# Row loads on ScalarE's queue, appends 1.25 steps apart, and FIRST_MOE from 92 to 80 in a graph layer with a mixture of experts

## What was changed

`FIRST_MOE` goes from 92 to 80. The eight appends of a node tile are placed at `45 + 10 i + 1.25 e` steps after the pair's beat, where they were at `47 + 16 i + 2 e`. `load_rows` becomes a function that takes the engine; for the tiles of all pairs but the last two, ScalarE issues it at the same place of its own order (eight steps ahead of the turn), and SyncE goes on issuing it for the last two pairs and for the slots at the end.

```diff
--- before.py
+++ after.py
@@ -23,7 +23,7 @@
 X_RING = 6
 W_RING = 3
 B_RING = 3
-FIRST_MOE = 92
+FIRST_MOE = 80
 LATE_MOE = 62
 AMONG = 36
 WARM = ((10.9, 2), (14.9, 1), (25.9, 2), (28.9, 1), (33.9, 1))
@@ -305,6 +305,19 @@
         def edge_steps(i):
             return min((i + 1) * WINDOW, ET)
 
+        def load_rows(eng, j):
+            q = plan.pair_of[j]
+            eng.wait_ge(s_appended, 16 * E * plan.sorted_upto[min(q, NS - 1) + 1])
+            for n in range(NS, q + 1):
+                eng.wait_ge(s_sent[n % 2], 16 * ROUTED * len(plan.pairs[n]))
+            if q >= MAYBE_FROM:
+                eng.wait_ge(s_pad_rows, 16 if q < NQ - 1 else 16 * (E + 1))
+            if j >= X_RING:
+                eng.wait_ge(s_yw, j - X_RING + 1)
+                eng.wait_ge(s_added, 16 * plan.added_before(j - X_RING + 1))
+            at = eng.value_load(row_list[0:1, j:j + 1], min_val=0, max_val=E * CAP)
+            eng.dma_start(x_in[:, j % X_RING, :], queue[bass.ds(at, P), :]).then_inc(s_xin[j % X_RING], 16)
+
         @block.sync
         def _(sp):
             def load_x(g):
@@ -383,7 +396,7 @@
                         sp.dma_start(stage[i][0:2 * P, :].rearrange("(b p) n -> p b n", p=P), rows[:, i, 1, :, :]).then_inc(s_staged, 16)
                     for i in range(m):
                         for e in range(E):
-                            yield at + 47 + (16 * i + 2 * e)
+                            yield at + 45 + (10 * i + 1.25 * e)
                             if e == 0:
                                 sp.wait_ge(s_staged, 16 * (tiles[-1] + 1))
                                 sp.wait_ge(s_tail_clear, 32)
@@ -394,19 +407,6 @@
                             n = sp.value_load(at_queue[0:1, k:k + 1], min_val=0, max_val=E * CAP)
                             sp.dma_start(queue[bass.ds(n, P), :], stage[i][bass.ds(source, P), :]).then_inc(s_appended, 16)
 
-            def load_rows(j):
-                q = plan.pair_of[j]
-                sp.wait_ge(s_appended, 16 * E * plan.sorted_upto[min(q, NS - 1) + 1])
-                for n in range(NS, q + 1):
-                    sp.wait_ge(s_sent[n % 2], 16 * ROUTED * len(plan.pairs[n]))
-                if q >= MAYBE_FROM:
-                    sp.wait_ge(s_pad_rows, 16 if q < NQ - 1 else 16 * (E + 1))
-                if j >= X_RING:
-                    sp.wait_ge(s_yw, j - X_RING + 1)
-                    sp.wait_ge(s_added, 16 * plan.added_before(j - X_RING + 1))
-                at = sp.value_load(row_list[0:1, j:j + 1], min_val=0, max_val=E * CAP)
-                sp.dma_start(x_in[:, j % X_RING, :], queue[bass.ds(at, P), :]).then_inc(s_xin[j % X_RING], 16)
-
             def load_weights(j):
                 sp.wait_ge(s_list, plan.pair_of[j] + 1)
                 e = sp.value_load(expert_list[0:1, j:j + 1], min_val=0, max_val=E - 1)
@@ -429,8 +429,9 @@
                 if j == 0:
                     sp.wait_ge(s_tables, 1)
                 load_weights(j)
-                yield at - 8
-                load_rows(j)
+                if plan.pair_of[j] >= NS:
+                    yield at - 8
+                    load_rows(sp, j)
                 yield at + 3
                 load_bias(j)
                 if j in plan.held:
@@ -545,6 +546,10 @@
 
             def tile_work(j):
                 at = plan.spots[j]
+                if plan.pair_of[j] < NS:
+                    yield at.turn - 8
+                    act.wait_ge(s_list, plan.pair_of[j] + 1)
+                    load_rows(act, j)
                 yield at.scale
                 act.wait_ge(s_list, plan.pair_of[j] + 1)
                 scale_rows(j)
```

## What the kernel has to compute

```python
def graph(v, edge_weight, src, dst):              # v: layernorm(x), 6250 x 256
    agg = segment_sum(v[src] * edge_weight[:, None], dst)   # 206250 edges
    h = agg + epsilon * v
    h = relu(layer_norm(h @ w1.T + b1))           # 256 -> 512
    return relu(layer_norm(h @ w2.T + b2))        # 512 -> 256

def experts(xt):                                  # xt: layernorm(x)
    top_p, top_idx = top_k(softmax(xt @ Wr + br), 2)
    weights = top_p / top_p.sum(-1)
    y = gelu(expert_ln(xt) @ W1[e] + b1[e]) @ W2[e] + b2[e]   # 256 -> 1024 -> 256
    return sum of weights * y over the two experts chosen

x = x + graph(layernorm(x), ...)
x = x + experts(layernorm(x))
```

## Where the time went without the edit

| what | value |
|---|---|
| median of 3 runs | 2436.71 us (2433.94 to 2438.51) |
| the profiled execution, its own time | 2435.75 us |
| its span in the profile | 2434.0 us |
| PE (TensorE) busy | 2033.7 us, 84% |
| POOL (GpSimd) busy | 1712.9 us, 70% |
| DVE (VectorE) busy | 1301.7 us, 53% |
| ACT (ScalarE) busy | 649.4 us, 27% |
| mean granted TensorE clock | 0.916 of full speed |
| row loads (x_in), issue to landing, median | 3.9 us |

### Its profile

One profiled execution on the slowest core, in us unless ns is written; L12 is line 12 of the kernel. 1 busy time (PEld: TensorE's weight loads), 2 busy tenths in 40 slices (PEclk: granted clock), 3 DMA queues, 4 the chain that ended last, 5 costly groups with the idle time before them and its releaser, 6 DMA issues.

```text
span 2434.0 us, 41125 instructions
## 1 busy us (share of the span) xinstructions
PE 2033.7 (84%) x9940; PEld 1615.1 (66%) x9940; DVE 1301.7 (53%) x4835; ACT 649.4 (27%) x1576; POOL 1712.9 (70%) x1728
## 2 busy tenths in 40 slices
PE   0678777788988888888888888988888988898897
PEld 0344445577767677676677677777777777677786
DVE  6355454565466456455566456556454566455411
ACT  4101002123223223222123223323323233223442
POOL 0777777777777777777777777777777777776222
PEclk9777888889989999999989999999999999988999
DMA  9954545657766766766666766766766776766663
GB/s 314 306 166 133 157 139 175 170 172 207 222 201 181 212 203 199 212 186 206 180 188 199 213 198 201 237 196 192 228 185 205 201 215 179 213 202 198 172 206 92
DMA packets 227213, 478.46 MB, mean 197 GB/s; under 512 B 42528, under 2 KB 141984, under 8 KB 221216
## 3 DMA queue, kind: packets, MB, share of 16 engines
q0 software_dynamic: 92592, 225.96, 35.1%
q1 hardware_dynamic: 134384, 249.80, 31.3%
HBM read 427.40 MB, written 96.12 MB: 215 GB/s over the span
## 4 chain that ended last, share of the span: by engine, by line
PE 39%; POOL 21%; DMA 15%; issue 11%; DVE 9%; SPq 2%; ACT 1%; ACTq 0%; DVEq 0%; POOLq 0%
POOL gathered L590 20%; PE window L681 13%; DMA gathered<-normed_nodes,src_sb 13%; PE up L777 9%; PE down_bank L788 8%; PE node L723 3%; DVE select L924 2%; PE node L705 2%; POOL out L622 2%; DVE n_stats L974 1%; DMA sorted_rows<-rows 1%; PE node L757 1%; PE node L737 1%; PE node L715 1%; PE node L731 1%
## 5 line engine op out<-in xcount | busy, mean ns | idle before, releaser
L590 POOL DMA_INDIRECT gathered<-normed_nodes,src_sb x1612 | 1540.4, 956 | 544.2 <-issue 504.3
L681 PE MATMUL window<-gathered,select 128*128 128x256 f32 x3224 | 1004.0, 429 | 269.7 <-DMA gathered<-normed_nodes,src_sb 194.4
L924 DVE TENSOR_SCALAR select<-const,rel_sb,wgt_sb 128x128 f32<-128x128 f32 x1612 | 546.1, 364 | 848.4 <-PE window L681 802.2
L681 PEld LDWEIGHTS window<-gathered,select 128*128 128x128 f32 x3224 | 610.0, 209 | 522.7 <-issue 298.0
L777 PEld LDWEIGHTS up<-xt,w_now 128*128 128x128 f32 x3296 | 421.9, 204 | 53.3 <-ACT xt L531 43.2
L777 PE MATMUL up<-xt,w_now 128*128 128x128 f32 x3296 | 431.8, 288 | 23.2 <-ACT xt L531 23.2
L788 PE MATMUL down_bank<-w_all,hid_t 128*128 x1648 | 396.9, 384 | 9.9 <-ACT hid_t L542 5.3
L788 PEld LDWEIGHTS down_bank<-w_all,hid_t 128*128 128x128 f32 x1648 | 311.1, 192 | 65.7 <-issue 25.8
L542 ACT ACTIVATE hid_t<-up,small 128x128 f32<-128x128 f32 x824 | 235.3, 369 | 314.2 <-PE up L777 303.5
L622 POOL DMA_INDIRECT out<-y_sb,goes_to x97 | 154.8, 1596 | 137.0 <-DVE y_sb L1169 101.8
L531 ACT ACTIVATE xt<-xt_bank,small 128x128 f32<-128x128 f32 x206 | 83.4, 454 | 419.2 <-issue 245.7
(11 more groups left out here) (166 smaller groups left out, 1365.4 us busy)
## 6 DMA issues: line engine op xcount, KB each, us to landing
w_now<-expert_w SPq DMA_DIRECT2D x103, 1024.0 KB, 6.5
expert_queues<-sorted_rows SPq DMA_DIRECT2D x360, 130.0 KB
gathered<-normed_nodes,src_sb POOLq DMA_INDIRECT x1612
x_in<-expert_queues SPq DMA_DIRECT2D x103, 130.0 KB, 3.9
bias<-expert_b SPq DMA_DIRECT2D x103, 128.0 KB
sorted_rows<-rows SPq DMA_DIRECT2D x45, 260.0 KB, 3.6
w_all<-expert_w SPq DMA_DIRECT2D x8, 1024.0 KB, 17.2
w_all<-x SPq DMA_DIRECT2D x7, 896.0 KB, 11.8
```

What stands on the lines that cost most here:

```text
L590: pool.indirect_dma_start(gathered[:, n % RING, :], None, x_scratch, bass.IndirectOffsetOnAxis(ap=src_sb[:, n:n + 1], axis=0)).then_inc(s_ ...
L681: nc.tensor.matmul(window[i % 2][:, 0:D], select[:, n % SELS, :], gathered[:, n % RING, :], start=(n % WINDOW == 0), stop=(n + 1 == edge_s ...
L924: dve.tensor_scalar(select[:, n % SELS, :], iota, rel_sb[:, n:n + 1], wgt_sb[:, n:n + 1], ALU.is_equal, ALU.mult).then_inc(s_select, 1)
```

## A guess before measuring

GpSimd's gathers and adds, unchanged in number, were taken to bound the loop, with room on TensorE. 2436.7 - 7.5 + 2.5 = 2431.7 us; predicted 2431.5 us, range 2421 to 2443.

## Timing with the edit

Change in run time: +2.2%.

The changed kernel takes 2487.28 us (2487.16 to 2493.39), against 2436.71 us before: 1.0218 times as long, with a 95% interval of 1.0205 to 1.0232. It is slower by about 50 us, outside the range that was forecast. The profiled execution took 2487.28 us, with a span of 2485.4 us. In the profile after, most lines of the kernel have moved by about 5: the gather L590 is L595, the edge product L681 is L686, the up product L777 is L782; the append L395 is L408, and the row load L408 is L319.

A forecast was written before the change was run, and what follows sets the result against it.

The forecast's parts named there:

- GpSimd sets the pace, and TensorE has room: Loop, 300 to 2150 us: GpSimd's gathers and adds account for 1851.1 us of 1850; TensorE waited 150.9 us for gathered rows.
- One tile leaves the tail, 7.5 us gained: Tail after the loop: one expert tile fewer, since the last pair starts two inside the loop; gain at most 7.5 us.
- Given back: 2 to 3 us for both: Loop's last 30 steps hold one tile more; last pair's first tile comes 7.5 us before its rows: 2 to 3 us lost.
- a stall of a few steps is covered by the ring of 16 gathers: Appends before a pair's first tile: twelve steps sooner leaves little slack, but the gather buffers absorb short stalls; no cost priced.
- The way to the other side: ScalarE's row load blocks on appends, delaying node chain and TensorE 0.7 us in 21 pairs: about 2444 us; slower 0.18.

## Review

### Why the prediction was wrong

**The main cause.** The appends were placed 1.25 steps apart in the order of SyncE, but each takes about 2.0 us to issue there and a step lasts 1.35 us, so they became one block of up to 30 us (fourteen in 29.13 us in one trace), and each weight or bias load that stands inside or behind the block comes late. A step is one edge tile, and SyncE issues the DMAs in its order. In the changed kernel VectorE waited 98.1 us for biases that way (none listed before), TensorE 92.1 us for the layer norm behind it (6.4 before, and 48.2 with the biases in time), and GpSimd 43.6 us more for TensorE. Two comparisons show it. With the bias loads alone put ahead of the block, the time fell from 2487.3 to 2460.4 us, and the last gather started 33.3 of the 50.9 us earlier that it had lost. With the first tile at its old place of 92 steps the changed kernel took 2512.3 us, and with the weight and bias loads put ahead of the block beside that, 2442.1 us: 70 us by the place of two loads in one engine's order.

**The rest.** With the bias loads ahead of the block the kernel is still 24 us above the one before. Its profiled execution has a span 29.9 us longer than the one before: 17.6 us ahead of the last gather and 12.3 us behind it. The part behind is a price of that edit: a bias load waits for its buffer, SyncE stood 86.7 us in such waits at the end, the loads of rows came behind them, and TensorE stood 9.5 us at once for one. For the part ahead the traces show two candidates, and no run tells them apart. The closer placement had made the sixteen appends only 3.6 us quicker from first to last, while the first tile was moved up by 12 steps, 16 us, so its rows are not there: TensorE waited 31.5 us for rows (8.9 before). And the tiles' new places put GELUs between the square roots of the layer norms: ScalarE loaded a table 158 times instead of 120, and VectorE waited 56.5 us for a square root (2.8 before). With the loads ahead of the block and the first tile six steps later (86) the kernel took 2438.9 us; there the waits were 13.3 and 7.6 us, the tables 112, and the tail's bias loads in their old place, so all three changed together.

**"GpSimd sets the pace, and TensorE has room"** described the kernel before rightly. The counts of gathers and adds are unchanged, a gather takes 957 ns as before (956). It did not hold for the kernel after, where TensorE's waits broke it: they held GpSimd's buffers, and the loop no longer went by the number of gathers and adds.

**"One tile leaves the tail, 7.5 us gained"** had the size right, but not as a gain of this kernel. The stretch from the last pair's first dense product to the end is 8.9 us shorter; the stretch from the last gather to that product grew from 14.0 to 23.4 us. From the last gather to the end it is 204.3 against 203.8 us, and nothing was gained. With the loads ahead of the block and the first tile at 86, which takes the same tile out of the tail, it is 198.5 us, 5.3 us less than before.

**"Given back: 2 to 3 us for both"** is the step that failed. It priced only the end of the loop and the last pair, and let all other pairs go free with the sentence that a stall of a few steps is covered by the ring of 16 gathers; the loop lost 50.9 us ahead of the last gather. The stalls recur over the pairs (19 waits of VectorE for a bias), in several engines one behind the other, up to 14.4 us at once in VectorE, and GpSimd's longest wait for a buffer grew from 0.3 to 6.0 us. The numbers to see it were at hand: the prediction itself had 14 us for eight appends, and so 28 us for sixteen against the 25 us of their 18.75 steps, but used them for the rows alone and never asked what else stands in SyncE's order between step 45 and 64.

**The way to the other side** that was named, ScalarE held at the row load until the appends have landed, happens and isn't the main cause. In the trace of the kernel with early biases ScalarE issues that load at 2041.01 us, after the last append has landed at 2040.28 us, and its next activation starts at 2041.45 us. The Trainium skill, DMA: Bandwidth & Descriptors, section "Anatomy of one DMA — SWDGE (gpsimd) path", says that a DMA's semaphore wait is done by the sequencer that issues it, ahead of dispatch; the trace agrees, with 65.6 us in nine waits of ScalarE put down to the appends in that kernel. But with the first tile's rows back on SyncE the time was 2462.8 against 2460.4 us, though the rows came later there, so a small cost of the hold isn't excluded. The size named, 0.7 us in each of 21 pairs or 15 us, is less than a third of the 50.9 us that the loop lost.

**Left open.** The closer appends on the old kernel, with the rows on SyncE, were not run, so the share of each of the three parts alone is not known; the runs show the parts together and the loads taken out of the block. Nor was a kernel run with the first tile at 80 and the GELUs moved off the square roots, or with the bias loads early in the loop alone, which would divide the 24 us that are left. With all row loads back on SyncE the time was 2477.1 us, some 10 us below the change, with spreads that meet; why is not settled.

### What to carry to other kernels

A place in a woven order is not a time: sum what each issue costs on its engine over the stretch, and where the sum is more than the steps give it, list all that stands behind the block and when each is used. Before placing many slow issues closer together, move the loads with a deadline ahead of them, and ask what a moved load waits for itself: it then holds what stands behind it. When tiles move, look also at what they come to stand between in each engine's order, ScalarE's functions above all. And an engine's slack is spent by each stall in each period, so a stall that a ring covers once must be priced by the number of periods.

### What the runs showed of the hardware

An append, a DMA from DRAM to DRAM with two offsets read from memory, keeps SyncE for 2.0 to 2.1 us (fourteen in 29.13 us), although its DMA instruction itself is in the profile with 0.54 us. In one chain of waits an append's instruction starts at 2014.92 us and the next at 2016.83 us, and the reads of the two offsets (L406 and L407) lie between. A weight load and the bias load behind it, with one offset each, start 1.1 to 1.2 us apart.

In the changed kernel a row load lands in 2.7 us (median of the 86 from ScalarE's queue) and 3.8 us (median of 17 from SyncE's); the latter all stand at the end, from 2311 us on, so the two queues are not compared. The row load at 2041.01 us in the kernel with early biases, beside weight loads of 1 MB that SyncE had sent at 2038.72 and 2040.99 us, took 8.5 us. A table load takes ScalarE 1.28 us, and the places of the expert tiles alone changed their number from 120 to 158.
